# Stacked score products, one gate-bias product a batch, and the attention residual on VectorE

**Trace summary.** How to read it: one execution, slowest core, us unless ns; L and a number is a source line. 1 busy time by engine, 2 the same in 40 slices (tenths; PEclk the granted TensorE clock), 3 DMA queues, 4 the chain that set the end, 5 groups by cost and what they waited for, 6 DMA issues and landing times.

```text
span 233.7 us, 4257 instructions
## 1 busy us (share of the span) xinstructions
PE 216.4 (93%) x1160; PEld 117.4 (50%) x1160; DVE 180.3 (77%) x466; ACT 155.0 (66%) x311; POOL 158.2 (68%) x211
## 2 busy tenths in 40 slices
PE   6759889999999989799999899999999999999983
PEld 2514566867787655344544344444444444444431
DVE  4567988977897756799885989976889876768771
ACT  2348476886786669576779676676666766776661
POOL 1678997998776417888653877666685665555561
PEclk9999999999998899999999999999999999999998
DMA  5896000000000257752055567045467063466301
GB/s 176 288 420 247 4 0 1 1 3 0 0 4 0 68 137 169 179 146 39 11 164 126 126 127 181 1 141 134 126 151 205 31 169 93 105 180 158 112 3 45
DMA packets 12361, 24.94 MB, mean 107 GB/s; under 512 B 1234, under 2 KB 2228, under 8 KB 12340
## 3 DMA queue, kind: packets, MB, share of 16 engines
q1 hardware_dynamic: 12340, 24.69, 38.1%
HBM read 23.38 MB, written 1.31 MB: 106 GB/s over the span
## 4 chain that ended last, share of the span: by engine, by line
PE 54%; POOL 11%; issue 5%; ACT 2%; DVE 1%; POOLq 0%; DVEq 0%
PE bank L486 15%; PE bank L487 15%; PE bank L488 15%; POOL side_lo L1626 7%; PE bank L596 2%; POOL w_lo L1517 2%; PE bank L556 1%; PE bank L609 1%; PE bank L627 1%; PE bank L728 1%; ACT prob_t L864 1%; PE bank L617 0%; PE bank L581 0%; PE bank L580 0%; POOL rstd L1482 0%
## 5 line engine op out<-in xcount | busy, mean ns | idle before, releaser
L1626 POOL TENSOR_TENSOR side_lo<-prob_t,side_hi 128x512 f16<-128x512 f32 x67 | 77.6, 1159 | 42.0 <-ACT side_hi L993 40.4
L1361 DVE SCALAR_TENSOR_TENSOR bank<-bank,fb,score 128x512 f32<-128x512 f32 x63 | 47.6, 755 | 13.7 <-PE bank L488 12.4
L993 ACT ACTIVATE side_hi<-prob_t 128x512 f16<-128x512 f32 x67 | 42.0, 628 | 24.0 <-DVE prob_t L1370 23.8
L985 ACT ACTIVATE score<-bank,fb 128x512 f32<-128x512 f32 x68 | 46.3, 681 | 14.6 <-PE bank L488 13.7
L486 PE MATMUL bank<-xt_hi,w_hi 128*128 128x512 f16 x136 | 51.6, 379 | 0.0
L487 PE MATMUL bank<-xt_lo,w_hi 128*128 128x512 f16 x136 | 51.5, 379 | 0.0
L488 PE MATMUL bank<-xt_hi,w_lo 128*128 128x512 f16 x136 | 51.5, 379 | 0.0
L1370 DVE TENSOR_TENSOR prob_t<-bank,cw_all 128x512 f32<-128x512 f32 x63 | 43.6, 692 | 6.5
L486 PE MATMUL bank<-side_hi,w_hi 128*128 128x512 f16 (+1 forms) x69 | 26.0, 377 | 3.7 <-POOL side_lo L1626 3.5
L488 PE MATMUL bank<-side_hi,w_lo 128*128 128x512 f16 (+1 forms) x69 | 25.9, 376 | 0.0
L487 PE MATMUL bank<-side_lo,w_hi 128*128 128x512 f16 (+1 forms) x69 | 25.9, 376 | 0.0
(11 more groups left out here) (165 smaller groups left out, 365.8 us busy)
## 6 DMA issues: line engine op xcount, KB each, us to landing
cw_all<-cw_scratch SPq DMA_DIRECT2D x24, 512.0 KB, 6.2
cw_all<-cw_scratch SPq DMA_DIRECT2D x8, 384.0 KB, 5.1
w_raw<-w_in SPq DMA_DIRECT2D x3, 960.0 KB, 10.0
x<-x_in SPq DMA_DIRECT2D x4, 256.0 KB, 8.2
cw_all<-cw_scratch SPq DMA_DIRECT2D x8, 128.0 KB, 2.8
fside<-fside_in SPq DMA_DIRECT2D x1, 768.0 KB, 9.3
y_out<-x SPq DMA_DIRECT2D x3, 256.0 KB, 6.5
att<-att_in SPq DMA_DIRECT2D x1, 512.0 KB, 5.0
```

Source lines behind the costliest of these rows:

```text
L985: nc.scalar.activation(silu[:, par, :], bank[2 * par][:, :], ACT.Silu, bias=cols(fb, FB_B1 + j, 1)).then_inc(silu_ready, 1)
L993: nc.scalar.activation(h_hi[:, (b + r) % HBUFS, :], h_v[:, (b + r) % 2, :], ACT.Copy).then_inc(h_hi_ready, 1)
L1361: nc.vector.scalar_tensor_tensor(h_u[:, :], h_u[:, :], cols(fb, FB_B3 + j, 1), silu[:, par, :], ALU.add, ALU.mult).then_inc(u_ready, 1)
L1626: nc.gpsimd.tensor_tensor(h_lo[:, at, :], h_v[:, (b + r) % 2, :], h_hi[:, at, :], ALU.subtract)\
```

**Starting point.**

| what | before |
|---|---|
| median of three runs | 234.9 us (233.45 to 235.46) |
| profiled execution | 235.44 us, span 233.7 us |
| TensorE busy | 216.4 us (93%) |
| VectorE, ScalarE, GpSimd busy | 180.3, 155.0, 158.2 us |
| chain that ended last | TensorE 54%, GpSimd 11%, issue 5% |
| first score products | at 14.8 us |

**Reference program.**

```python
q, k, v = split_heads(layernorm(x) @ Wq.T + bq), split_heads(ctx @ Wk.T + bk), split_heads(ctx @ Wv.T + bv)
scores = where(mask == 0, -1e9, q @ k.T / sqrt(8)) + attn_bias
x = x + tanh(g_xattn[0]) * (softmax(scores) @ v @ Wo.T + bo)
h = layernorm(x)
w = softmax(h @ gw + gb)                  # 4 of 32 experts kept per token
y = sum_e w[e] * ((silu(h @ w1[e] + b1[e]) * (h @ w3[e] + b3[e])) @ w2[e] + b2[e])
z = silu(h @ sw1 + sb1) * (h @ sw3 + sb3) @ sw2 + sb2
x = x + tanh(g_ffn[0]) * (y + z)
```

**Change tried.** The queries of batches 1 to 3 are copied by transfers into `q_stack`, where each group of four heads (32 rows) stands three times, high, low, high; the keys are stacked as high, high, low and spread by GpSimd. One product with 96 rows then gives the three terms for four heads, and four of them, of 128 columns each, a tile. Batch 0 keeps its products. The gate's bias is one product for the four tiles of a batch. x leaves the output product: VectorE multiplies the bank by the gate and adds x, so the output weights and their bias are no longer gated by ScalarE. VectorE spreads keys for batch 0 alone. ScalarE's scaling and GpSimd's low part of the second query move forward, and eight further products of zeros stand before the second transposes.

```diff
-        kbd_hi = sb("kbd_hi", [P, BATCHES * HK], F16)
-        kbd_lo = sb("kbd_lo", [P, BATCHES * HK], F16)
+        kbd_hi = sb("kbd_hi", [P, HK], F16)
+        kbd_lo = sb("kbd_lo", [P, HK], F16)
+        k_stack = sb("k_stack", [P, CHUNKS, (BATCHES - 1) * KEYS], F16)
+        kbd_stack = sb("kbd_stack", [P, BATCHES - 1, CHUNKS, P], F16)
+        q_stack = sb("q_stack", [STACK, 2, CHUNKS, SEQ], F16)
+        own_head = sb("own_head", [P, HPC], F32)
...
+            def stack_keys():
+                sp.wait_ge(k_stack_cleared, 1)
+                sp.wait_ge(k_step, 3)
+                for s, part in enumerate((k_hi, k_hi, k_lo)):
+                    for g in range(CHUNKS):
+                        sp.dma_start(k_stack[s * CROWS:(s + 1) * CROWS, g, :],
+                                     part[g * CROWS:(g + 1) * CROWS, KEYS:BATCHES * KEYS]).then_inc(k_stacked, 16)
+
+            def stack_queries(b):
+                sp.wait_ge(q_hi_ready, b + 1)
+                if b == 3:
+                    sp.wait_ge(score_psum, 2 * TPB)
+                for s in (0, 2, 1):
+                    if s == 1:
+                        sp.wait_ge(q_lo_ready, b + 1)
+                    part = q_lo if s == 1 else q_hi
+                    for g in range(CHUNKS):
+                        sp.dma_start(q_stack[s * CROWS:(s + 1) * CROWS, b % 2, g, :],
+                                     part[g * CROWS:(g + 1) * CROWS, b % 2, :]).then_inc(q_stacked[b], 16)
+
+            stack_keys()
+            for b in range(1, BATCHES):
+                stack_queries(b)
...
+                if soon(n):
+                    nc.tensor.matmul(product_bank(n)[:, 0:TE].rearrange("p (t e) -> p t e", t=TPB), bo_pick[:, :],
+                                     bo_rows[:, DIM:DIM + EXPERTS].unsqueeze(1).to_broadcast([2 * KEYS, TPB, EXPERTS]),
+                                     start=True, stop=True)
                 for t in range(TPB):
                     out = cols(product_bank(n), t, EXPERTS)
                     th, tl = cols(xt_hi, b * TPB + t), cols(xt_lo, b * TPB + t)
-                    if soon(n):
-                        nc.tensor.matmul(out, bo_pick[:, :], bo_rows[:, DIM:DIM + EXPERTS], start=True, stop=False)
-                    nc.tensor.matmul(out, th, gw_hi[:, :], start=not soon(n), stop=False)
-                    nc.tensor.matmul(out, th, gw_lo[:, :], start=False, stop=False)
-                    mm = nc.tensor.matmul(out, tl, gw_hi[:, :], start=False, stop=True)
+                    nc.tensor.matmul(out, th, gw_hi[:, :], start=not soon(n), stop=False, skip_group_check=soon(n))
+                    nc.tensor.matmul(out, th, gw_lo[:, :], start=False, stop=False, skip_group_check=soon(n))
+                    mm = nc.tensor.matmul(out, tl, gw_hi[:, :], start=False, stop=True, skip_group_check=soon(n))
                 mm.then_inc(logit_psum, 1)
...
-                if t.place == 0:
-                    pe.wait_ge(q_hi_ready, t.batch + 1)
-                    pe.wait_ge(q_lo_ready, t.batch + 1)
-                    pe.wait_ge(kbd_hi_ready, t.batch + 1)
-                    pe.wait_ge(kbd_lo_ready, t.batch + 1)
+                if t.n == 0:
+                    pe.wait_ge(q_hi_ready, 1)
+                    pe.wait_ge(q_lo_ready, 1)
+                    pe.wait_ge(kbd_hi_ready, 1)
+                    pe.wait_ge(kbd_lo_ready, 1)
+                elif t.place == 0:
+                    pe.wait_ge(q_stacked[t.batch], 16 * 3 * CHUNKS)
+                    pe.wait_ge(kbd_stacked, t.batch)
                 if t.after(2):
                     pe.wait_ge(shifted, t.n - 1)
                 if not t.after(TPB):
                     pe.wait_ge(side_hi_ready, t.n + 1)
                     pe.wait_ge(side_lo_ready, t.n + 1)
                 nc.tensor.matmul(bank[t.par][:, :], ident16[:, :], cols(side_hi, t.place, HK), start=True, stop=False)
-                nc.tensor.matmul(bank[t.par][:, :], ident16[:, :], cols(side_lo, t.place, HK), start=False, stop=False)
-                split_product(bank[t.par][:, :], cols(q_hi, t.n), cols(q_lo, t.n), cols(kbd_hi, t.batch, HK),
-                              cols(kbd_lo, t.batch, HK), start=False).then_inc(score_psum, 1)
+                nc.tensor.matmul(bank[t.par][:, :], ident16[:, :], cols(side_lo, t.place, HK), start=False, stop=t.batch > 0)
+                if t.batch == 0:
+                    split_product(bank[t.par][:, :], cols(q_hi[:, 0, :], t.n), cols(q_lo[:, 0, :], t.n), kbd_hi[:, :],
+                                  kbd_lo[:, :], start=False).then_inc(score_psum, 1)
+                    return
+                for g in range(CHUNKS):
+                    mm = nc.tensor.matmul(cols(bank[t.par], g), cols(q_stack[:, t.batch % 2, g, :], t.place),
+                                          kbd_stack[0:STACK, t.batch - 1, g, :], start=False, stop=True,
+                                          skip_group_check=True)
+                mm.then_inc(score_psum, 1)
...
-                nc.tensor.matmul(bank[6][:, 0:DIM], ident, cols(x, t.n), start=False, stop=False)
...
                 if (c, r) == (FIRST_C, 1):
+                    keep_warm(8, bank[2])
...
-                nc.scalar.activation(cols(q_hi, n, SEQ), qf[:, n % 2, :], ACT.Copy).then_inc(q_hi_ready, 1)
+                if n == 2:
+                    act.wait_ge(score_psum, TPB)
+                if n == 3:
+                    act.wait_ge(q_stacked[1], 16 * 3 * CHUNKS)
+                nc.scalar.activation(q_hi[:, n % 2, :], qf[:, n % 2, :], ACT.Copy).then_inc(q_hi_ready, 1)
...
-            act.wait_ge(gates_ready, 1)
-            bo_own = rows[0:2 * KEYS, ROW_BO:ROW_BO + DIM]
-            nc.scalar.activation(bo_own, bo_own, ACT.Copy, scale=gates[0:2 * KEYS, 0:1]).then_inc(bo_gated, 1)
-            nc.scalar.activation(a("wo"), a("wo"), ACT.Copy, scale=gates[:, 0:1]).then_inc(wo_gated, 1)
-            act.wait_ge(bo_gated, 1)
...
-            def residual_copy(t):
-                if not t.exists:
-                    return
-                act.wait_ge(attn_psum, t.n + 1)
-                nc.scalar.activation(cols(x1, t.n), bank[6][:, 0:DIM], ACT.Copy).then_inc(x1_ready, 1)
-
             def step(c, r):
                 if (c, r) == B2_AT:
                     b2_high()
                 runs_out = isinstance(c, int) and c >= LOOP_END
                 prob_t_copy(Tile(c, r, -1))
-                residual_copy(Tile(c, r, -3))
...
+                if (c, r) == (FIRST_C, 3):
+                    query_scale(1)
                 exps(Tile(c, r, 0))
                 if (c, r) == (FIRST_C, 2):
                     bounds(2, MASK_CUT, TILES * KEYS)
                     sides_hi(3)
-                if (c, r) == (FIRST_C, 3):
-                    query_scale(1)
...
+            nc.vector.tensor_reduce(own_head[:, :], a("head_of_row").rearrange("p (g h) -> p h g", g=CHUNKS), AXX, ALU.add)\
+                .then_inc(own_ready, 1)
...
+            def residual(t):
+
+                if not t.exists:
+                    return
+                dve.wait_ge(attn_psum, t.n + 1)
+                nc.vector.scalar_tensor_tensor(cols(x1, t.n), bank[6][:, 0:DIM], gates[:, 0:1], cols(x, t.n),
+                                               ALU.mult, ALU.add).then_inc(x1_ready, 1)
...
                 score_maximum(Tile(c, r, 0))
+                residual(Tile(c, r, -3))
+                residual_wait(Tile(c, r, -3))
                 if moments_of is None:
                     shift_scores(Tile(c, r, 0))
-                residual_wait(Tile(c, r, -3))
-                if moments_of is None:
...
-                if isinstance(c, int) and (c, r) in KEYS_AT:
-                    keys_apart(KEYS_AT[c, r])
...
+            def keys_stack_apart(b):
+                if b == 1:
+                    pool.wait_ge(k_stacked, 16 * 3 * CHUNKS)
+                    pool.wait_ge(own_ready, 1)
+                keys = k_stack[:, :, (b - 1) * KEYS:b * KEYS]
+                nc.gpsimd.tensor_tensor(
+                    kbd_stack[:, b - 1, :, :].rearrange("p g (h k) -> p g h k", h=HPC),
+                    keys.unsqueeze(2).to_broadcast([P, CHUNKS, HPC, KEYS]),
+                    own_head[:, :].unsqueeze(1).unsqueeze(3).to_broadcast([P, CHUNKS, HPC, KEYS]), ALU.mult)\
+                    .then_inc(kbd_stacked, 1)
...
-            QUERY_LO_AT = {(0, 0): 1, (0, 3): 2, (1, 2): 3}
+            QUERY_LO_AT = {(-1, 3): 1, (0, 3): 2, (1, 2): 3}
             SIDES_AT = {(-1, 0): 1, (-1, 1): 2, (-1, 2): 3}
-            KEYS_AT = {(-1, 1): 1, (0, 1): 2, (1, 1): 3}
+            KEYS_AT = {(0, 0): 1, (0, 2): 2, (1, 1): 3}
...
```

More of the change, by code:

```diff
@@ L63 @@
 B2_ROWS = CW_W + 2
+CROWS = HPC * HD
+STACK = 3 * CROWS
 CHUNK = 4
@@ L122, in program @@
         qf = sb("qf", [P, 2, SEQ], F32)
-        q_hi, q_lo = sb("q_hi", [P, TOKENS], F16), sb("q_lo", [P, TOKENS], F16)
+        q_hi, q_lo = sb("q_hi", [P, 2, SEQ], F16), sb("q_lo", [P, 2, SEQ], F16)
         score = sb("score", [P, TPB, HK], F32)
@@ L182, in program @@
```

(20 more changed lines are left out.)

**Predicted.** TensorE was taken to bound the attention's tile loop, narrowly; of about 10 us work removed, gains of 1, 2 and about 2 us would start feed-forward about 5 us earlier, giving 230.3 us, range 227.3 to 234.0.

**Effect.** The kernel now needs 2.7% more time.

The changed kernel took 244.16 us (median of four runs, 240.62 to 249.4) beside 235.18 us before; the ratio is 1.0269, with an interval of 1.0173 to 1.0365. Two of the four runs, 246.63 and 249.4 us, ran at a lower mean granted TensorE clock (0.933 and 0.916) and are in the median but not in the ratio, which rests on 240.62 and 241.68 us.

What follows compares the result with a forecast made beforehand.

Steps and rivals of the forecast that it cites:

- The step that failed: Query stacking transfers: said to follow the weights' landing with some steps of slack, first batch's tightest; no time given.
- TensorE's clock: Tile loop: fewer columns bring 1.2 GHz stretches, plus a 2 us wait; about 237 us; slower by over 1%: 0.10.
- TensorE's saving: Attention tiles: four 128-column products replace three score products, about 0.3 us less; x's product saves 0.42 us a tile.
- What of it reaches the end: Tile loop: of about 10 us TensorE work, gains of 1, 2 and about 2 us; feed-forward begins about 5 us earlier.
- VectorE's load: Tile loop: key products leave, 16 residuals of about 0.29 us come; level at 12 to 13 us per four tiles.

**Why the prediction was wrong.**

The prediction was 230.3 us, by 10 us of work taken off TensorE of which 5 us would reach the end; the changed kernel took 240.62 and 241.68 us in the two executions that the ratio rests on, 2.7% more than before.

- **The main cause is the number of stacking transfers.** Twelve a batch are started one after the other at 0.59 us each, about 7 us, and the last lands 1.8 to 2.6 us later. Batch 1's train began at 25.44 us; TensorE had nothing else in order before tile 4's scores and stood still for 3.93 us, and for 2.45 us more at tile 8. With the same bytes in 4 transfers of 96 rows the kernel took 232.5 us, 0.991 of before, and no wait for a transfer was left; with 2 transfers and a sixth of the bytes 231.7 us, 0.988. Both carry other rows than the computation needs, while every product and shape stays. So the number of transfers decides between 2.7% slower and about 1% faster.
- **The step that failed** is the sentence that the stacking transfers "fall after the weights have landed and have some steps of slack; the first batch's are the tightest". That the first batch is the tightest was right, and the bandwidth was free (from 28 to 38 us the DMA engines were busy for 0.12 of the time). The slack was too short: from batch 1's first start at 25.44 us to the time when tile 4 came without a wait, 31.12 us in the kernel with two transfers, are 5.7 us, while twelve starts and the last landing took 9.2, to 34.62 us. What was missed is that each start has a price on its queue, the same 0.59 us for 32 rows and for 96, and that twelve such prices add up. No term of the sum stood for them.
- The Trainium skill, "DMA: Bandwidth & Descriptors", section "Rules for kernel authors", says to join many small transfers into one large one and that under 64 KB mostly overhead is paid. For the first the runs agree: a transfer of 32 KB cost 0.59 us of queue and one of 96 KB the same. Between these two sizes they show no change.
- **TensorE's clock** was named as the way to the other side (about 237 us, with two or three stretches at 1.2 GHz and a wait of 2 us). The mechanism came, with larger waits. After the first wait TensorE ran at a granted clock of 0.50 for 7.3 us, and tile 4 to tile 5 took 5.6 us instead of 3.7; after the second it stayed at 1.00. A second low stretch, 8.1 us at 0.58 ahead of the feed-forward stage, had a shorter forerunner in the kernel before (3.7 us at 0.54). With zeros multiplied in the waits the clock stayed at 1.00 behind the first one too, and tile 4 to tile 5 took 3.2 us, but the kernel still took 240.0 us, 1.019 of before. So the waits, and not the clock, carry most of the loss.
- **TensorE's saving** was right in kind and undersized: four stacked products take 0.22 us for three times 0.215 us, so 0.43 us a tile go instead of the estimated 0.3. The Trainium skill, "TensorE: Matmul & The Clock Gate", section "Wait — 56ns, not 53.3ns?", has 55.6 ns between starts for 128 columns; the 0.22 us for four agree.
- **What of it reaches the end** was oversized. Without the long train the change is worth 0.9% to 1.3%, which is 2 to 3 us, not 5. In the kernels with two and with four transfers tile 4 to tile 12 took 29.4 and 29.0 us instead of 31.65, about 0.3 us a tile out of the 0.85 that left TensorE. VectorE's load stayed level, as forecast: 12.24 to 12.28 us from 38 to 52 us, although a residual takes 0.345 us and not the 0.29 that was counted.
- **Where the rest of the gain stayed** is argued, not shown. In VectorE's order the residual now stands ahead of the shift of the scores, and waits there for the output product. In both kernels with a shorter train, from 28 to 60 us, ScalarE waited 4.1 us in four waits for shifted scores (before 1.6 us in one), and TensorE 3.1 us in four for the exponentials (before 1.0 us in one). That the residual's place takes part of the gain fits these waits; no run moved it alone. The kernel with the residual and the gate bias alone took 233.7 us, 0.9955 of before with an interval that contains 1; its TensorE waited 3.5 us for the exponentials, and its VectorE was busy for 13.72 of 14 us from 38 to 52 us, as it had the key products back too. The clock may have taken some as well: with four transfers the granted clock from 62 to 80 us was 0.79, beside 0.91 before.
- What was not tried: starting part of the transfers from a second engine's queue, and the full computation with fewer transfers (the four wide ones do not carry the right rows, since a group's rows lie on other partitions).

**What to carry to other kernels.**

Count transfers, not only bytes: multiply their number by the start time of one on its queue (here 0.59 us), add one landing, and hold the sum against the time between the data's birth and its first reader. A wait of TensorE in the middle of a kernel can cost more than its length: behind the 3.93 us wait the products ran at half clock, behind the 2.45 us wait they did not. Work taken off the busiest engine is not worth its own length when others stand close behind: here about 10 us off TensorE brought 2 to 3. A step that moves to another engine should be looked at for its place in that engine's order, and not only for its time.

**What was not expected of the hardware.**

A start of a query transfer on this queue took 0.51 to 0.60 us in nearly all cases, with 32 rows or with 96, and single ones 0.99 to 1.8 us; no run shows why. While TensorE stood still the granted clock was 0.50 from 31.6 us on, and it stayed there for 7.3 us of unbroken work after the wait. The time of one and the same kernel goes with the clock: the one with the residual alone took 233.2 to 233.7 us in four executions at a mean granted clock of 0.999, 236.4 to 236.5 us in two at 0.982 to 0.983, and 239.1 us in one at 0.968.
